# A convolution-like kernel on one core: the second projection stores pairs of groups and writes its right products to adjacent PSUM columns

### Which function is being tuned?

```python
# layer 0
x = x + _L0_conv_ref(_gn(x), ...)     # norm, gated projection, mix, norm, projection, gate
# layer 1, of pair = _gn(x)
left  = jnp.einsum('bikd,ed->bike', pair, Wa) + ba
right = jnp.einsum('bkjd,ed->bkje', pair, Wb) + bb
upd   = jnp.einsum('bikd,bkjd->bijd', left, right)
x = x + pair + upd
```

### Which lines change?

Two left steps are followed by two right steps. A stage tile holds two groups, so that a store takes 2 MB in runs of 1 KB, and there are three such tiles in place of four of half the size. The tiles for loads are two in place of four. A split now belongs to the unit four ahead. The right products go to adjacent PSUM columns, and the eviction reads them with the four positions innermost; the third, interleaved copy of the bias rows is gone.

```diff
@@ -1189,9 +1189,6 @@
                                             ALU.subtract))
                     for u in range(1, QT):
                         chain(dve.tensor_copy(p.kap1[:, q, u * C:(u + 1) * C], p.kap1[:, q, 0:C]))
-                chain(dve.tensor_copy(p.kap1[:, 2, :].rearrange("p (c i) -> p i c", i=QT),
-                                      p.kap1[:, 1, :].rearrange("p (i c) -> p i c", i=QT)))
-
                 for q in range(2):
                     chain(dve.tensor_scalar(diag[:, q, :], p.ident[:, :], p.st1[:, q:q + 1], None, ALU.mult))
                 dve.sem_inc(operand, 1)
@@ -1212,7 +1209,7 @@
     UR = IB // 2
     with ExitStack() as ctx:
         sb = lambda n, s, d: ctx.enter_context(nc.sbuf_tensor("sq_" + n, s, d))
-        XR, YR, SR = 4, 4, 4
+        XR, YR, SR = 2, 4, 3
 
 
         x = [sb(f"x{k}", [C, UR, 128], F32) for k in range(XR)]
@@ -1220,7 +1217,8 @@
         yl = [sb(f"yl{k}", [C, UR, 128], F16) for k in range(YR)]
         yth = [sb(f"yth{k}", [C, 128, 128], F16) for k in range(2)]
         ytl = [sb(f"ytl{k}", [C, 128, 128], F16) for k in range(2)]
-        stage = [sb(f"stage{k}", [128, NCH, 2 * CH * IB], F16) for k in range(SR)]
+
+        stage = [sb(f"stage{k}", [128, NCH, 2, 2 * CH * IB], F16) for k in range(SR)]
         bank = [ctx.enter_context(nc.psum_tensor(f"sqbank{k}", [128, QT, C], F32)) for k in range(8)]
         loaded = [p.sem(f"sq_loaded{k}") for k in range(XR)]
         x_hi = p.sem("sq_x_hi")
@@ -1248,28 +1246,39 @@
 
         def steps(left, right):
 
-            return [(g, r) for g in range(G) for r in (False, True) if (right if r else left)]
+            return [(2 * h + j, r) for h in range(G // 2) for r in (False, True) if (right if r else left)
+                    for j in range(2)]
+
+        def tile_of(q, h):
+
+            if isinstance(q, int) and q in (0, SQUARES):
+                order = (2, 0, 1, 2)
+            else:
+                order = (0, 1, 2, 0, 1, 2, 0, 1)
+            k = order[h]
+            before = order[:h].count(k)
+            if not (isinstance(q, int) and q == 0):
+                before = (q - 1) * (3, 3, 2)[k] + (1, 1, 2)[k] + before
+            return k, before
 
         def first_batch(q):
             return q if isinstance(q, int) and q == 0 else (2 * q - 1) * (G * B)
 
-        def first_group(q):
-            return q if isinstance(q, int) and q == 0 else (2 * q - 1) * G
-
-        def spread(n):
-
-            return bank[n % 8][:, :, :].rearrange("p i c -> p (i c)").rearrange("p (c i) -> p i c", i=QT)
-
-        def half_of(s, right, half, m):
-            tile = stage[s % SR][:, :, :]
+        def half_of(k, g, right, half, m):
+            tile = stage[k][:, :, g % 2, :]
             if not right:
                 return batch_of(tile.rearrange("p h (i q c) -> p h i q c", c=CH, q=2), 0, half, m)
             return tile.rearrange("p h (q c i) -> p h q c i", q=2, c=CH)[:, :, half, :, m * QT:(m + 1) * QT]
 
         def bank_of(n, right):
-            if not right:
-                return bank[n % 8][:, :, :].rearrange("p i (h c) -> p i h c", c=CH)
-            return spread(n).rearrange("p i (h c) -> p h c i", c=CH)
+            order = "p i (h c) -> p h c i" if right else "p i (h c) -> p i h c"
+            return bank[n % 8][:, :, :].rearrange(order, c=CH)
+
+        def split_in(s, left, right):
+
+            if not left:
+                return ()
+            return (YR + s,) if right else (YR + 2 * s, YR + 2 * s + 1)
 
         with nc.Block() as block:
             @block.sync
@@ -1280,26 +1289,31 @@
                                  p.x1[:, it * 128 + u * UR:it * 128 + (u + 1) * UR, kt * 128:(kt + 1) * 128]
                                  ).then_inc(loaded[u % XR], 16)
 
-                def store(q, s, g, right):
+                def store(q, k, g, right):
                     it, kt = q // KT, q % KT
                     parts, rows, blk = (p.b_parts, it, kt * G + g) if right else (p.a_parts, kt, it * G + g)
-                    store_stage(sp, stage[s % SR], parts, rows, blk).then_inc(stored[s % SR], 16)
-
+                    sp.dma_start(parts[:, rows, :, blk:blk + 2, :].rearrange("h p b n -> p h (b n)"),
+                                 stage[k][:, :, :, :].rearrange("p h b n -> p h (b n)")).then_inc(stored[k], 16)
+
+                def load_ahead(v):
+
+                    if v + XR < SQUARES * U:
+                        sp.wait_ge(x_lo, v + 1)
+                        load((v + XR) // U, (v + XR) % U)
                 for u in range(XR):
                     load(0, u)
+                for v in range(YR):
+                    load_ahead(v)
                 for q in range(SQUARES + 1):
-                    for s, (g, right) in enumerate(steps(q < SQUARES, q > 0)):
-                        if not right:
-
-                            for u in (2 * g, 2 * g + 1):
-                                at = q * U + u + XR
-                                if at < SQUARES * U:
-                                    sp.wait_ge(x_lo, q * U + u + 1)
-                                    load(at // U, at % U)
-                        sp.wait_ge(v_lo, first_batch(q) + (s + 1) * B + LO0)
-                        store(q - int(right), s, g, right)
+                    left, right = q < SQUARES, q > 0
+                    for s, (g, r) in enumerate(steps(left, right)):
+                        for v in split_in(s, left, right):
+                            load_ahead(q * U + v)
+                        if g % 2:
+                            sp.wait_ge(v_lo, first_batch(q) + (s + 1) * B + LO0)
+                            store(q - int(r), tile_of(q, s // 2)[0], g - 1, r)
                 for k in range(SR):
-                    sp.wait_ge(stored[k], 16 * (SQUARES * 2 * G // SR + 1))
+                    sp.wait_ge(stored[k], 16 * ((SQUARES - 1) * (3, 3, 2)[k] + 2 * (1, 1, 2)[k]))
 
             @block.tensor
             def _(pe):
@@ -1315,14 +1329,15 @@
                                 pe.wait_ge(x_lo, q * U + (u + 1))
                             pe.wait_ge(v_lo, first_batch(q) + (n + 1))
                             pe.matmul(bank[n % 8][:, :, :].rearrange("p i c -> p (i c)"), lhsT=p.half_ones[:, :],
-                                      rhs=p.kap1[:, 2 * int(r), :], start=True, stop=False)
+                                      rhs=p.kap1[:, int(r), :], start=True, stop=False)
                             for v in range(QT):
                                 if r:
                                     t = g * IB + m * QT + v
-                                    hi, lo, dst = yth[1 - k][:, t, :], ytl[1 - k][:, t, :], spread(n)[:, v, :]
+                                    hi, lo = yth[1 - k][:, t, :], ytl[1 - k][:, t, :]
                                 else:
                                     t = (m % 2) * QT + v
-                                    hi, lo, dst = yh[u % YR][:, t, :], yl[u % YR][:, t, :], bank[n % 8][:, v, :]
+                                    hi, lo = yh[u % YR][:, t, :], yl[u % YR][:, t, :]
+                                dst = bank[n % 8][:, v, :]
                                 pe.matmul(dst, lhsT=hi, rhs=wh[:, :], start=False, stop=False)
                                 pe.matmul(dst, lhsT=hi, rhs=wl[:, :], start=False, stop=False)
                                 last = pe.matmul(dst, lhsT=lo, rhs=wh[:, :], start=False, stop=(v == QT - 1))
@@ -1351,35 +1366,26 @@
 
             @block.scalar
             def _(act):
-                for k in range(SR):
-                    act.sem_inc(stored[k], 16)
-
                 def split(q, u):
                     act.wait_ge(loaded[u % XR], (q * (U // XR) + (u // XR + 1)) * 16)
                     if not (isinstance(q, int) and q == 0 and u < YR):
                         act.wait_ge(turned, q * U + u - (YR - 1))
                     act.activation(yh[u % YR][:, :, :], x[u % XR][:, :, :], ACT.Copy, scale=p.st1[:, 0:1]).then_inc(x_hi, 1)
 
-                def split_next(q, g, j):
-                    u = 2 * (g + 1) + j
-                    split(q + u // U, u % U)
-
                 def body(q, k, left, right):
                     for s, (g, r) in enumerate(steps(left, right)):
+                        tile, before = tile_of(q, s // 2)
                         for m in range(B):
                             n = s * B + m
-                            if m == 0:
-                                act.wait_ge(stored[s % SR], (first_group(q) // SR + (s // SR + 1)) * 16)
+                            if m == 0 and g % 2 == 0 and not (isinstance(before, int) and before == 0):
+                                act.wait_ge(stored[tile], before * 16)
                             act.wait_ge(projected, first_batch(q) + (n + 1))
-                            act.activation(half_of(s, r, 0, m), bank_of(n, r), ACT.Copy).then_inc(v_hi, 1)
-                            if left and m == 1 and not (isinstance(q, int) and q == SQUARES - 1 and g == G - 1):
```

(35 more changed lines are left out.)

### Where does the old version spend its time?

How to read it: one execution, slowest core, us unless ns; L and a number is a source line. 1 busy time by engine, 2 the same in 40 slices (tenths; PEclk the granted TensorE clock), 3 DMA queues, 4 the chain that set the end, 5 groups by cost and what they waited for, 6 DMA issues and landing times. The chain is left out here.

```text
span 4384.1 us, 77814 instructions
## 1 busy us (share of the span) xinstructions
PE 3750.8 (86%) x26789; PEld 2915.8 (67%) x26789; DVE 2803.3 (64%) x4010; ACT 2597.9 (59%) x3593; POOL 2412.5 (55%) x1223
## 2 busy tenths in 40 slices
PE   6995999999996999994777777579999996788787
PEld 3555888888885888882222222368888885676676
DVE  7985777777774323236999999878878862222222
ACT  6874777777774555554777787555666641222222
POOL 1114666666663555554888888699998940000000
PEclk9997999999998999997999999889999998899899
DMA  7765889898896999994888888599999989999998
GB/s 248 275 230 193 292 298 314 288 316 296 286 319 225 381 392 390 398 370 187 304 303 301 303 301 302 174 259 302 303 307 303 307 237 395 404 406 404 406 404 335
DMA packets 1106100, 1365.97 MB, mean 312 GB/s; under 512 B 25754, under 2 KB 964052, under 8 KB 1099828
## 3 DMA queue, kind: packets, MB, share of 16 engines
q1 hardware_dynamic: 1105972, 1364.25, 88.7%
HBM read 833.59 MB, written 530.55 MB: 311 GB/s over the span
## 5 line engine op out<-in xcount | busy, mean ns | idle before, releaser
L802 PE MATMUL mix_bank<-mix_pb,mix_pa 128*128 128x384 f16 x2304 | 767.6, 333 | 218.2 <-DMA mix_pa<-a_parts 217.3
L803 PE MATMUL mix_bank<-mix_pb,mix_pa 128*128 128x384 f16 x2304 | 765.6, 332 | 0.0
L804 PE MATMUL mix_bank<-mix_pb,mix_pa 128*128 128x384 f16 x2304 | 764.4, 332 | 0.0
L633 PE MATMUL zset<-const_rows,pj_rt 128*128 128x256 f16 x2304 | 628.7, 273 | 44.8 <-POOL pj_yl L612 44.8
L635 PE MATMUL zset<-wh,pj_yh 128*128 128x256 f16 x2304 | 628.6, 273 | 0.0
L637 PE MATMUL zset<-wh,pj_yl 128*128 128x256 f16 x2304 | 628.6, 273 | 0.0
L636 PE MATMUL zset<-wl,pj_yh 128*128 128x256 f16 x2304 | 628.6, 273 | 0.0
L687 DVE SCALAR_TENSOR_TENSOR zset<-zset,pj_sig 128x512 f32<-128x512 f32 x576 | 401.8, 699 | 267.8 <-ACT pj_sig L659 267.8
L891 DVE SCALAR_TENSOR_TENSOR mix_o<-mix_bank,mix_res 128x384 f32<-128x384 f32 x384 | 206.4, 555 | 563.4 <-PE mix_bank L804 403.7
L802 PEld LDWEIGHTS mix_bank<-mix_pb,mix_pa 128*128 128x128 f16 x2304 | 332.0, 144 | 281.5 <-issue 233.3
L876 ACT ACTIVATE mix_res<-mix_res,mix_st 128x1152 f32<-128x1152 f32 x128 | 173.1, 1352 | 577.5 <-DMA mix_res<-x 577.5
(11 more groups left out here) (226 smaller groups left out, 9767.0 us busy)
## 6 DMA issues: line engine op xcount, KB each, us to landing
mix_pb<-b_parts SPq DMA_DIRECT2D x128, 1152.0 KB, 10.8
mix_pa<-a_parts SPq DMA_DIRECT2D x128, 1152.0 KB, 13.0
x_rows<-in_x SPq DMA_DIRECT2D x24, 3072.0 KB, 14.0
r_rows<-r_full SPq DMA_DIRECT2D x24, 3072.0 KB, 18.4
a_parts<-pj_stage_a SPq DMA_DIRECT2D x72, 1024.0 KB, 5.0
b_parts<-pj_stage_b SPq DMA_DIRECT2D x72, 1024.0 KB, 8.0
ab_sum<-mix_o SPq DMA_DIRECT2D x128, 576.0 KB, 9.7
join_x<-in_x SPq DMA_DIRECT2D x96, 768.0 KB
```

Source lines behind the costliest of these rows:

```text
L633: pe.matmul(dst, lhsT=rt[k][:, t0 // QT, kt * 128:(kt + 1) * 128], rhs=p.const_rows[:, u, w], start=True, stop=False)
L802: pe.matmul(dst, lhsT=a_hi, rhs=b_hi, start=(kt == 0), stop=False)
L803: pe.matmul(dst, lhsT=a_hi, rhs=b_lo, start=False, stop=False)
L804: last = pe.matmul(dst, lhsT=a_lo, rhs=b_hi, start=False, stop=(kt == KT - 1))
```

### What were the times without the change?

| What | Value |
|---|---|
| Time, median of 3 | 4387.75 us (4383.96 to 4388.45) |
| The profiled execution's own time, and its span | 4385.91 us, 4384.1 us |
| Busy over the span: PE, DVE, ACT, POOL | 86%, 64%, 59%, 55% |
| 2880 to 2900 us (first square): PE, POOL busy | 11.79, 20.00 of 20 us |
| 3570 to 3590 us (last right square): PE, POOL busy | 20.00, 0.00 of 20 us |
| 3610 to 3630 us: PE busy | 0.00 of 20 us |
| 3690 to 3710 us (second mix): DMA share, GB/s | 1.04, 403 |
| Loads of x in the stage: 144 of 512 KB, issue to landing | 7.4 us |
| Stores of the stage: 72 + 72 of 1024 KB, issue to landing | 8.6 and 9.0 us |

### Faster or slower?

The kernel needs nearly the same time, 0.23% less.

The changed kernel takes 4378.62 us (median of 12 runs, 4369.25 to 4381.36) against 4388.10 us before, timed beside it (median of 12). The ratio is 0.9977, 95% interval 0.9969 to 0.9986: faster by some 9.5 us, where 44 were forecast. The profiled execution has a span of 4376.8 us.

What follows compares the result with a forecast made beforehand. The prediction took GpSimd's turns, 4.85 us a unit, to bound the second projection's loop; 27 us from the loop and 21 less about 4 us behind the last turn summed to 44 us, giving 4344 us, range 4318 to 4388.

Steps and rivals of the forecast that it cites:

- the loop: Second projection, GpSimd's 144 turn units: 4.89 us a unit after the change, 0.19 x 144 = 27 us saved.
- The pace of right products: TensorE in the second projection: right products at the left pace, 0.66 us saved a batch, 190 us over 288 batches.
- The tail: 32 right batches behind GpSimd's last turn: 32 x 0.66 = 21 us saved, less about 4 us for a larger last store.
- the strongest way to the other side: Loads with two buffers, queued behind 2 MB stores: 5.4 us a unit, loop 46 us longer, tail returns 17, time 4417 us.
- GpSimd's floor: Second projection: GpSimd turns 144 units at 2.78 + 2.07 = 4.85 us, 698 us in all, unchanged by the diff.
- The relief of the DMA engines: Second projection: stores in 1 KB runs relieve DMA engines (308 GB/s, share 1.08), allowing GpSimd's pace, no gain of its own.
- The slower strided read: Evictions by ScalarE and VectorE: a slower strided PSUM read would push towards a slower kernel; no size given.

### Why was the prediction wrong: the loop kept its pace?

The main cause of the small gain is the cut from four load tiles to two. With two, a unit can be loaded only after the split two units earlier, and ScalarE waited 212 us of 600 for loads where it had waited 89. With a third tile the kernel took 4335.8 us, against 4375.3 us for the same kernel with two (both with two loops unrolled and a smaller bias tile, so that a third fits): 39.5 us, more than the 35 us by which the forecast was off. The wait alone would not show it: with four tiles and the adjacent columns alone ScalarE waited 177 us for loads, and the loop was still faster than before, 5.02 us a unit against 5.09.

**The pace of right products: right.** It was said that writing to adjacent columns would bring right products from 0.11 to 0.055 us. They start 0.06 us apart now. The Trainium skill, "PSUM — Partial Sum Buffer", section "Specifications (TRN2)", says that access to PSUM that isn't contiguous slows matmuls; the trace agrees, 0.11 us with every fourth column and 0.06 us side by side.

**The tail (behind the last turn): right.** Forecast was 21 us saved there less 4 us for a larger last store, 17 in all. Measured were 18.8 us saved and 2.6 us more until the mix loads, 16.2 in all. That the kernel became faster at all, as forecast, is owed to the tail alone.

**The loop: wrong, and this is the step that failed.** The prediction took GpSimd's own 4.85 us a unit and a little for waits, "I take 4.89 us a unit: 0.19 x 144 = 27 us", and said that GpSimd's 31 us of waiting for TensorE (in 600 us) should go. That wait rose to 59 us, a unit took 5.14 us, and the loop became 6.8 us longer instead of 27 shorter. What failed was to price the two load tiles only as a risk. The prediction named them as the strongest way to the other side, at 5.4 us a unit, and put the wait for loads at nothing in the likeliest case. GpSimd's floor, its pace where nothing else holds it, was read well: with three load tiles the turns went at 4.86 us a unit, with no loads at all at 4.83, and with three tiles the gain on the kernel before was 46 us, close to the 44 forecast. There is some luck in it: 4.85 adds the mean lengths of two copies whose records overlap a little, and GpSimd's busy time a unit was 4.72 us before (556.41 us for 118 units) and 4.82 with three tiles.

What the two tiles cost is seen in the traces as a round of one load tile, in the mean from 2900 to 3500 us. After the change it took 10.5 us: 5.7 from the load's issue to its landing, 0.4 until ScalarE's split, 1.15 for it, 0.9 until VectorE's split, 2.3 for that, and the next load went out 0.03 us later. With two tiles that is 5.25 us a unit, with nothing to spare. With three tiles the round took 14.7 us, 4.9 a unit, and for 3.8 us of it the data had landed and waited for ScalarE.

Could the rows of before have shown it? Loads took 7.4 us to land in the median, ScalarE's split 1.15 us and VectorE's 1.9 us:

```profile
L1391 DVE SCALAR_TENSOR_TENSOR sq_yl<-sq_x,st,sq_yh 128x1024 f16<-128x1024 f32 x116 | 219.9, 1895 | 77.0 <-ACT sq_yh L1361 76.5
```

With two tiles half of that sum, 5.2 us, is the least a unit can take while loads land so late, above the 4.89 us that were assumed. That spoke for counting them. That 5.2 is also near the 5.14 measured is luck: the landing came down, and the waits between the steps, which the sum leaves out, and a longer split of VectorE's took its place. With the median landing after the change, 5.3 us, the same sum gives 4.4 us (VectorE's split at 2.3), too little.

**The landing time misleads.** Loads landed faster after the change, in 5.3 us in the median instead of 7.4 (5.4 and 7.6 in the stretch from 2900 to 3500 us), and still ScalarE waited more than twice as long. What fell was the lead: from a load's issue to the split that uses it went 9.0 us in the median before, 5.9 after, and 11.5 with three tiles. Nor did four tiles before give a lead of four units: SyncE issued a load 8.3 us, in the median, after its tile had come free; it spent 514 of the 600 us on issuing (68 after). The views of the loads' issues, before and after (least, median and most ns of an issue, then us to landing):

```profile
L1279 SPq DMA_DIRECT2D sq_x<-x x115: 686/1667/3917, 2899.7 to 3497.2; - x115
...
DMA to landing us min/median/max: 5.9/7.6/9.6
```

```profile
L1288 SPq DMA_DIRECT2D sq_x<-x x114: 367/368/862, 2906.1 to 3498.3; - x114
...
DMA to landing us min/median/max: 3.9/5.4/9.1
```

So the change moved what a load waits for from SyncE's queue to the tile.

**The relief of the DMA engines: right, but unused.** Between 3400 and 3500 us the share fell from 1.08 at 308 GB/s to 0.95 at 301. The room it made was taken up only with the third tile, at 320 GB/s from 2900 to 3500 us.

**The slower strided read: didn't happen.** With right columns read 512 B apart, VectorE's evictions behind the last turn, where all are right ones, took 0.69 us and ScalarE's 0.60 us in the mean, as before.

Put together: the adjacent columns alone, on the kernel before, took 4359.0 us, a gain of 23 us; the whole change gains 9.5 us (in the same round of runs its two-tile stand-in, at 4375.3, gains 7), so the pairs, the new order and the two load tiles together gave about 13 to 16 us of it back; with a third load tile the whole is worth 46 us. That two tiles and not GpSimd and VectorE slowing each other held the loop is shown by the third tile, since with it VectorE was busier and GpSimd's copies slower, and the loop still faster. Why a load close behind a 2 MB store lands late is settled in part: the order in one queue is not the reason, since with the stores on a queue of ScalarE's own loads issued 2 to 4 us after a store still took 7.6 us, against 4.0 us with no store under way; sharing the engines would fit, and was not isolated.

TensorE's granted clock from 2900 to 3500 us was 0.99 of 2.4 GHz before and 0.92 after: for 99 of the 600 us it stood at the lower level, 1.2 GHz, with waits of 1 to 5 us for evictions around these times. With three tiles it was 0.98. The adjacent columns alone ran at 0.93, and their loop still went at 5.02 us a unit, so the clock alone doesn't make 5.14; whether it added to it was not isolated.

### What carries over to other kernels?

When a change pays for larger store tiles with fewer load tiles, count the ring: time to land, all the steps that hold a tile and the waits between them, divided by the number of tiles, against the pace of the slowest engine. The landing time of a median load without the waits gave too little here (4.4 us), that of a load close behind a large store too much (5.6 us, with 7.8 to land); 5.14 was measured. Where that range reaches above the pace, the wait belongs in the likeliest case and not among the risks. To see whether the tiles are the limit, look at how long after its tile comes free a load goes out: 0.03 us, where a third tile helped, or 8 us, where something else held it. And if loads wait more while they land sooner, it is the lead that is short.

### What did the runs show of the hardware?

GpSimd's turn copies, all of one shape, nearly all take either about 1.95 or about 3.0 us, and VectorE's split of one shape took 1.27 to 3.04 us in the changed kernel. Every copy of about 3.0 us overlapped splits of VectorE's by at least 1.0 us in the traces before, after and with three load tiles; many of the short ones met a split too, so meeting alone doesn't tell which is slowed. The sum of a unit's two turns stayed near one value, 4.85 us before, 4.78 after and 4.94 with three load tiles, so the floor that GpSimd sets includes this; two short copies would be 3.9 us.

The Trainium skill, "SBUF — State Buffer", section "SBUF: two separate sides", says that VectorE with two inputs from SBUF and GpSimd exclude each other at a shared port. The two lengths of a copy, 1.95 and 3.0 us, and the split's spread fit that; no run here shows the port itself.
